# Four graph-attention layers with layer norms: shift rows in bf16, masks on another engine, roots on ScalarE

**Trace summary.** The page is one execution under the profiler, slowest core; times in us unless marked ns, Lnnn a source line. Parts: engine busy times, 40 slices in busy tenths (PEclk is TensorE's granted clock), DMA queues, the critical chain, the costliest instruction groups (busy, mean ns, idle before and its releaser), DMA issues.

```text
span 393.3 us, 6127 instructions; the slowest of 8 cores (385.5 to 393.3 us)
## 1 busy us (share of the span) xinstructions
PE 314.6 (80%) x2162; PEld 159.0 (40%) x2162; DVE 298.0 (76%) x669; ACT 232.0 (59%) x367; POOL 58.3 (15%) x89
## 2 busy tenths in 40 slices
PE   1296898997975689999897766996968889989960
PEld 0132222331321357777675533795433323333320
DVE  0199899989687689999998846334797978786666
ACT  1053688795751478888583215571558768786640
POOL 8320022315426000000104200001100000001103
PEclk9999899998995999999999856898999989999995
DMA  6995000000005800000000000000023030100001
GB/s 133 200 179 91 1 2 1 2 0 1 2 0 83 132 0 2 2 2 2 2 1 3 1 0 0 2 2 0 5 50 121 0 109 2 54 1 2 0 0 53
DMA packets 11065, 12.23 MB, mean 31 GB/s; under 512 B 4438, under 2 KB 6870, under 8 KB 11036
## 3 DMA queue, kind: packets, MB, share of 16 engines
q0 software_dynamic: 3456, 6.29, 10.3%
q1 hardware_dynamic: 7580, 5.56, 5.2%
HBM read 17.47 MB, written 0.66 MB: 46 GB/s over the span
## 4 chain that ended last, share of the span: by engine, by line
PE 52%; DVE 28%; issue 9%; ACT 5%; DMA 4%; POOL 1%; SPq 0%; POOLq 0%; DVEq 0%; ACTq 0%
PE ps L908 7%; PE ps L898 5%; PE ps L1050 5%; PE ps L918 4%; DVE vf L1244 4%; DMA arena<-in_brow 4%; DVE arena L1320 4%; PE ps L794 4%; PE ps L1019 3%; PE ps L994 3%; DVE ks L1186 3%; PE ps L816 3%; PE ps L825 2%; PE ps L1061 2%; PE ps L836 2%
## 5 line engine op out<-in xcount | busy, mean ns | idle before, releaser
L673 ACT ACTIVATE arena<-mask_n,cols 128x512 f32<-128x512 f32 x38 | 27.2, 721 | 28.3 <-DVE mask_n L1499 28.2
L1404 DVE CUSTOM_DVE_ANT_0 arena<-ps,mask_n 128x1024 f32<-128x1024 f32 x32 | 39.0, 1218 | 3.4 <-PE ps L898 3.2
L794 PE MATMUL ps<-xT,wts 128*32 128x512 f32 x224 | 35.4, 675 | 6.3 <-DVE ks L1186 2.6
L642 ACT ACTIVATE arena<-arena,shmx 128x1024 f32<-128x1024 f32 x32 | 36.8, 1148 | 5.9 <-DVE shmx L1404 5.1
L1320 DVE SCALAR_TENSOR_TENSOR arena<-ps,mask_t 128x1024 f32<-128x1024 f32 x32 | 38.1, 1214 | 0.1
L580 ACT ACTIVATE arena<-arena 128x1024 f32<-128x1024 f32 x32 | 32.2, 1046 | 8.1 <-DVE arena L1320 8.1
L1050 PE MATMUL ps<-arena,v 128*33 128x512 f32 x128 | 34.0, 616 | 0.0
L908 PE MATMUL ps<-ident,arena 128*128 128x128 f32 x256 | 33.7, 274 | 0.3 <-ACT arena L619 0.3
L908 PEld LDWEIGHTS ps<-ident,arena 128*128 128x128 f32 x256 | 29.3, 140 | 5.9 <-issue 2.1
L816 PE MATMUL ps<-qs,ks 128*128 128x512 f32 x64 | 24.4, 466 | 7.8 <-DVE arena L1320 6.0
L994 PE MATMUL ps<-mask_t,ident_b 128*128 128x512 bf16 x72 | 28.6, 397 | 1.9 <-ACT ps L660 1.9
(11 more groups left out here) (152 smaller groups left out, 606.8 us busy)
## 6 DMA issues: line engine op xcount, KB each, us to landing
mask_t<-in_adj_t POOLq DMA_DIRECT2D x16, 256.0 KB, 11.6
adj_n<-in_adj_n POOLq DMA_DIRECT2D x8, 256.0 KB, 19.7
qs<-row_d SPq DMA_DIRECT2D x3, 512.0 KB, 4.8
ks<-row_d SPq DMA_DIRECT2D x3, 512.0 KB, 4.0
x<-in_x SPq DMA_DIRECT2D x2, 256.0 KB, 8.2
out<-x SPq DMA_DIRECT2D x2, 256.0 KB, 2.2
wts<-in_wts SPq DMA_DIRECT2D x1, 448.0 KB, 20.0
arena<-in_brow SPq DMA_DIRECT2D x1, 256.0 KB, 14.8
```

Source lines behind the costliest of these rows:

```text
L642: act.activation(prob1[:, n % RING1, :], prob1[:, n % RING1, :], ACT.Exp, scale=-1.0, bias=shmx[:, n % 4:n % 4 + 1], accum_out=den[:, n:n ...
L673: act.activation(prob[:, r, :], src, ACT.Exp, bias=bias).then_inc(s_exp[layer], 1)
L794: mm = pe.matmul(ps[D * r:D * r + D, head_bank(stage, e), :], wts[:, weights(stage, name), D * h:D * h + D], xT[:, cut(c)], start=True, st ...
L1404: dve.tensor_tensor_reduce(prob1[:, n % RING1, :], pf[:, 2 * (n % 2) * HALF:(2 * (n % 2) + 2) * HALF], mask_n[:, i, :], 1.0, -LEAST, ALU.a ...
```

**Starting point.**

| | value |
|---|---|
| time, median of three runs | 395.56 us (395.15 to 396.34) |
| the profiled execution's own time | 395.05 us |
| its span on the slowest core | 393.3 us |
| TensorE, matmuls | 314.6 us busy, 80% |
| VectorE | 298.0 us busy, 76% |
| ScalarE | 232.0 us busy, 59% |
| GpSimd | 58.3 us busy, 15% |
| chain that ended last | TensorE 52%, VectorE 28%, issue 9%, ScalarE 5% |
| granted TensorE clock, slowest core | 0.925 |

**Task.**

```python
# layer 2 (one head) and layer 3 (four heads, same form)
Wh = h @ W
s_i, s_j = Wh @ a1, Wh @ a2                      # query term, key term
e = leaky_relu(s_i[:, None] + s_j[None, :], 0.2)
e = where(mask, e, -inf)       # layer 2: adj > 0 or the diagonal
                               # layer 3: adj > 0, else -9e15 (a row with no neighbour averages all nodes)
h = elu(softmax(e) @ Wh)
x = layernorm(x + h)           # (y - mean) / sqrt(var + 1e-5)
```

**Patch.** Layers 2 and 3: the query term (0.2 times s_i) was added through two float32r rows, a rounded and a remainder one, beside the row of the negated shift. It is now folded into the shift, which is held as two bf16 rows (a rounded value and a remainder); `sel` and the rows become bf16, and the matmuls, copies and DMAs of the query rows go. A row of layer 3 without neighbours was recognised by a count of masked keys (16 matmuls and a comparison); now the maximum that the shift search has found is compared (`alone`), and GpSimd spreads the mean of the values with it. The masks of layers 2 and 3 are made by GpSimd instead of VectorE. The roots of most variances are taken by ScalarE (exp of -0.5 log) instead of GpSimd's power. ELU with the residual takes three operations instead of four. The transposes of layer 2's first normed half come behind its last weighing, and `half_scaled` and `turn_back` of layer 3 two tiles later.

```diff
-        rowst = sb("rowst", [P, NODES], F32R)
+        rowst = sb("rowst", [PLACED, 2, NODES], BF16)
+        parts = sb("parts", [P, 2, BLOCKS, PLACED], BF16)
+        alone = sb("alone", [P, BLOCKS])
+        vtot = sb("vtot", [P, F])
...
             def place_shift(n, c):
                 sp.wait_ge(s_shift[3], 2 * n + c + 1)
                 for it in blocks(c):
-                    sp.dma_start(rows_of[3][n][ROW_SHIFT:ROW_SHIFT + 1, it * P:(it + 1) * P].bitcast(F32),
-                                 nshift[:, n % 2, it:it + 1]).then_inc(s_place[n][c], 16)
-            sp.wait_ge(s_half[2], 2)
-            sp.wait_ge(s_zero, 1)
+                    for at in (0, LOW):
+                        sp.dma_start(rowst[at:at + 1, n % 2, it * P:(it + 1) * P], parts[:, n % 2, it, at:at + 1]
+                                     ).then_inc(s_place[n][c], 16)
...
             for j in range(BLOCKS):
+                pool.wait_ge(s_mask1, j + 1)
+                pool.tensor_scalar(adj_n[:, j, :], adj_n[:, j, :], 0.0, -BIG, ALU.is_le, ALU.mult).then_inc(s_mask3, 1)
+            pool.wait_ge(s_at_again, 16 * BLOCKS)
+            for j in range(BLOCKS):
+                pool.tensor_scalar(mask_t[:, j, :], mask_t[:, j, :], 0.0, -BIG, ALU.is_le, ALU.mult).then_inc(s_mask2, 1)
+            for j in range(BLOCKS):
                 pool.wait_ge(s_mask2, j + 1)
                 pool.tensor_tensor(diag_t[:, j, :], mask_t[:, j, j * P:(j + 1) * P], anti[:, :], ALU.mult).then_inc(s_diag, 1)
-            power(2, "", 1)
-            pool.wait_ge(s_s1, UNITS1)
-            pool.memset(qs[:, 3, :].bitcast(F32), 0.0).then_inc(s_zero, 1)
+            power(2, "", 0)
+            pool.wait_ge(s_vtot, 1)
             for c in range(2):
-                power(3, "", c)
-            pool.wait_ge(s_spare, 2)
+                pool.wait_ge(s_alone, c + 1)
+                for it in blocks(c):
+                    pool.tensor_scalar(spare[:, it, :], vtot[:, :], alone[:, it:it + 1], None, ALU.mult).then_inc(s_spare, 1)
+            pool.wait_ge(s_spare, BLOCKS)
...
-            def rows_high(stage, c):
-                act.wait_ge(s_ev["row_ps"], ev("row_ps", stage, c))
-                act.wait_ge(s_sel, 5)
-                for at in (ROW_HIGH, ROW_LOW):
-                    ins = act.activation(rowst[at:at + 1, cut(c)], ps[at:at + 1, bank_of(stage, c, "row"), :], ACT.Copy, scale=SLOPE)
-                ins.then_inc(s_ev["row"], 1)
...
-                act.activation(by_half(neg, c), by_half(cs, c), ACT.Exp).then_inc(s_ev["ex"], 1)
-                act.wait_ge(s_ev["ex"], ev("ex", stage, c))
-                act.activation(by_half(neg, c), by_half(neg, c), ACT.Relu, scale=-1.0, bias=unit[:, 0:1]
-                               ).then_inc(s_ev["e"], 1)
+                act.activation(by_half(neg, c), by_half(cs, c), ACT.Exp).then_inc(s_ev["e"], 1)
+            logs_taken = [0]
+            def root(stage, name, c):
+                k = 0 if name else 1
+                r = rstd[:, k, c * IB:(c + 1) * IB]
+                act.wait_ge(s_ev["var" + name], ev("var" + name, stage, c))
+                act.activation(r, mv[:, k, c * IB:(c + 1) * IB, 1], ACT.Ln, bias=eps[:, 0:1]).then_inc(s_logs, 1)
+                logs_taken[0] += 1
+                act.wait_ge(s_logs, logs_taken[0])
+                act.activation(r, r, ACT.Exp, scale=-0.5).then_inc(s_ev["rstd" + name], 1)
...
                 for s in range(total):
+                    if layer == 2 and s == ELU3:
+                        below_zero(3, 0)
                     exps(s)
...
             heads(2)
-            below_zero(3, 0)
+            root(3, "", 0)
             turned(3, 0)
             below_zero(3, 1)
             spread_queries(3, 0)
-            rows_high(3, 0)
+            root(3, "", 1)
             keep_values(3, 0)
...
-            def query_rows(stage, c):
-                for at in (ROW_HIGH, ROW_LOW):
-                    mm = pe.matmul(ps[at:at + 1, bank_of(stage, c, "row"), :], aa[:, stage - 2, 0:1], xT[:, cut(c)],
-                                   start=True, stop=True, skip_group_check=True)
-                mm.then_inc(s_ev["row_ps"], 1)
...
-                    mm = pe.matmul(ps[ROW_SHIFT:ROW_SHIFT + 1, bank_of(layer, c, "place"), k * P:(k + 1) * P],
-                                   nshift[:, 0, it:it + 1], ident[:, :], start=True, stop=True, skip_group_check=True)
+                    mm = pe.matmul(ps[0:PLACED, bank_of(layer, c, "place"), k * P:(k + 1) * P],
+                                   parts[:, 0, it, :], ident_b[:, :], start=True, stop=True, skip_group_check=True)
...
-                    pe.matmul(ps[:, r, :], sel[:, :], rows_of[layer][n][:, cut(c)], start=False, stop=True, skip_group_check=True
+                    pe.matmul(ps[:, r, :], sel[:, :], rowst[:, n % 2, cut(c)], start=False, stop=True, skip_group_check=True
...
-                def fall_back(c):
-                    pe.wait_ge(s_empty, 1)
+                def sum_values():
                     pe.wait_ge(s_ev["vsum"], ev("vsum", 3, 1))
-                    pe.wait_ge(s_placed[3], 2)
-                    for k, it in enumerate(blocks(c)):
-                        mm = pe.matmul(ps[:, 5 - c, k * P:(k + 1) * P], empty[:, it * P:(it + 1) * P], vsum[:, :],
-                                       start=True, stop=True, skip_group_check=True)
-                    mm.then_inc(s_spare_ps, 1)
+                    for r in range(H):
+                        mm = pe.matmul(ps[D * r:D * r + D, 5, 0:F], ones_f[:, :], vsum[:, :], start=True, stop=True,
+                                       skip_group_check=True)
+                    mm.then_inc(s_vtot_ps, 1)
...
                     if layer == 3:
-                        if s - FALLBACK_AT in (0, 1):
-                            fall_back(s - FALLBACK_AT)
+                        if s == FALLBACK_AT:
+                            sum_values()
                         if e >= 0 and e % 2 == 1:
                             weigh_pair(e - 1)
-                        if e >= BLOCKS and e % BLOCKS == 1:
+                        if e >= BLOCKS and e % BLOCKS == 3:
                             turn_back((e - BLOCKS) // TILES, (e - BLOCKS) % TILES // BLOCKS)
-                    if layer == 2 and s == total + lag - 2:
-                        turn_x(3, 0)
...
             heads(2)
+            turn_x(3, 0)
             pe.wait_ge(s_exp[2], TILES)
             spread_term(3, 0, 1, "keys")
             spread_term(3, 0, 0, "si")
-            query_rows(3, 0)
             term_columns(3, 0)
             values(3, 0)
             heads_rows(0)
-            pe.wait_ge(s_half[2], 2)
-            for c in range(2):
-                for j in range(BLOCKS):
-                    mm = pe.matmul(ps[:, 4 + c, :], ones_b[:, :], mask_t[:, j, cut(c)], start=j == 0, stop=j == BLOCKS - 1)
-            mm.then_inc(s_cnt, 1)
             pe.wait_ge(s_ev["si"], ev("si", 3, 0))
             turn_x(3, 1)
-            pe.wait_ge(s_empty, 1)
...
                 link(dve.scalar_tensor_tensor(shift[:, at], best, LEAST, query, ALU.max, ALU.add))
-                dve.scalar_tensor_tensor(nshift[:, n % 2, at], shift[:, at], SLOPE, shift[:, at], ALU.mult, ALU.max
-                                         ).then_inc(s_shift[layer], 1)
+                high, low = parts[:, n % 2, at, 0], parts[:, n % 2, at, LOW]
+                dve.scalar_tensor_tensor(high, best, SLOPE, shift[:, at], ALU.mult, ALU.max)
+                link(dve.scalar_tensor_tensor(most[:, at], best, SLOPE, shift[:, at], ALU.mult, ALU.max))
+                dve.tensor_tensor(low, most[:, at], high, ALU.subtract).then_inc(s_shift[layer], 1)
                 dve.wait_ge(s_shift[layer], 2 * n + c + 1)
+                if layer == 3 and n == 0:
+                    dve.tensor_scalar(alone[:, at], best, -0.5 * BIG, None, ALU.is_le).then_inc(s_alone, 1)
...
+                if stage == 4:
+                    dve.wait_ge(s_fallen, c + 1)
+                done("u", stage, c, dve.scalar_tensor_tensor(by_half(w, c), by_half(cs, c), 0.0, x, ALU.max, ALU.add))
                 dve.wait_ge(s_ev["e"], ev("e", stage, c))
-                link(dve.scalar_tensor_tensor(by_half(w, c), by_half(cs, c), 0.0, by_half(neg, c), ALU.max, ALU.subtract))
-                done("y", stage, c, dve.tensor_tensor(by_half(w, c), by_half(w, c), x, ALU.add))
+                done("y", stage, c, dve.scalar_tensor_tensor(by_half(w, c), by_half(neg, c), 1.0, by_half(w, c), ALU.min, ALU.add))
...
-                if n == UNITS1 + 1:
-                    dve.wait_ge(s_at_again, 16 * BLOCKS)
-                    for j in range(BLOCKS):
-                        dve.tensor_scalar(mask_t[:, j, :], mask_t[:, j, :], 0.0, -BIG, ALU.is_le, ALU.mult).then_inc(s_mask2, 1)
-                if n == UNITS1 + 4:
-                    for j in range(BLOCKS):
-                        dve.tensor_scalar(adj_n[:, j, :], adj_n[:, j, :], 0.0, -BIG, ALU.is_le, ALU.mult).then_inc(s_mask3, 1)
...
```

(132 more changed lines are left out.)

6 lines of the change are left out of this document (removed).

**After the run.** New time over old: 1.1085, so slower.

The changed kernel takes 437.78 us (median of four runs, 434.38 to 440.46) against 395.95 us of the kernel before in the same rounds: the ratio is 1.1085, with a 95% interval of 1.0974 to 1.1196. The medians given here are of all executions of a kernel, the ratios only of those that did not fall into the chip's slower state. The change costs 42 us, and no core is spared: the profiled spans run from 416.5 to 439.0 us, and the granted clock of TensorE from 0.83 to 0.87, where the kernel before had 385.5 to 393.3 us and 0.92 to 0.94.

What follows compares the result with a forecast made beforehand. The prediction took hand-overs between stages, more than one busy engine, to bound the kernel. Savings of 4 + 3 + 3 + 3.5 + 3 less 2 us made 14.5 us, so 381 us, range 374 to 389.

Steps and rivals of the forecast that it cites:

- twice as many tiny placing DMAs: Layer 3's shift rows: the doubled small DMAs should land within half a head; no time was set against them.
- The strongest way to slower: Layer 1's start: GpSimd's first masks collide with VectorE's eight, 2.5 us each, 20 us in all, 401 us; slower 0.06.
- End of layer 1: GpSimd takes VectorE's eight mask operations off the chain, so the last context matmuls wait less; saving 4 us.
- Opening of layer 2: Shifts placed by four bf16 matmuls, second half's query rows and VectorE step gone; saving 3 us after longer shift search.
- Layer 2 and the ELU and root of its first half: Layer 2's end: exponential ahead of the last tile, transposes behind the last weighing no longer delay its matmuls; saving 3 us.
- Into layer 3: Removing count matmuls and VectorE's test saves 3.5 us; query rows, row copies and fallback matmuls another 2 us.
- Layer 3 itself: Two more small VectorE operations in each of layer 3's shift searches cost about 2 us on a nearly bound engine.
- The last roots: The last roots were to save 1 us.

**Why the prediction was wrong.**

The change folds the query term into two bf16 shift rows, drops the count, and moves masks, roots and transposes. It was forecast at 381 us (374 to 389), faster with a chance of 0.90; it takes 437.78 us where the kernel before takes 395.95.

**The main cause.** The shift rows of layer 3's heads 1 to 3 are placed by DMAs that gather 128 single elements from 128 partitions into one row. The change made them 48 for 24, and of 2 bytes an element for 4. They landed 10.1 us after issue in the median and 18.0 at worst, where the kernel before had 2.0. TensorE waited 22 us for them, and came back from the waits at half clock. The proof is the run that changed only the elements moved: with the bf16 values in slots of 4 bytes, still 48 DMAs, they landed in 2.1 us, and the kernel took 389.85 us. Without any placing of heads 1 to 3 it took 386.16 us. So of the 51.6 us that the placing costs, the slots give back 47.9, and the 3.7 that are left are hardly clear of the noise (the ratios to the kernel before are 0.9812 and 0.9773, and their intervals overlap).

It took both, the narrow elements and the double number. With 24 DMAs of 2 bytes, the remainder row left out, TensorE waited 1.8 us, and the kernel took 0.9883 of the time of the kernel before, some 391 us. DMAs of 2 bytes landed some 1.8 us apart and were issued 0.6 us apart, so each further one landed later.

**The step that failed.** Against the gains the prediction set "twice as many tiny placing DMAs, which should land within half a head". It saw the number double, gave it nothing in the sum, and had no word on the width that was halved. Half a head of layer 3 takes some 10.5 us; the eight DMAs of head 1's first half took 22.5 us from the first issue to the last landing, with those of the second half among them. That term decided the outcome. With 24 DMAs of 2 bytes the landing was 5.0 us, with 48 it was 10.1. With 4 bytes, in two kernels that held the rows in float32r, it was 2.1 for either number. By the Trainium skill, page "DMA: Bandwidth & Descriptors", section "Specifications", transfers under 512 bytes are done as read-modify-write. Both widths lie far below that bound, and they land 2.1 and 10.1 us after issue. The traces show when the elements land, but not what the 2-byte ones wait for; that cause stays open. So does whether it is their width or their spacing in the row, as the slots changed both.

**The wait costs more than its length.** On the slowest cores, the two halves of heads in layer 3 that end in the waits take 21 us longer in the changed kernel than in the one with 4-byte slots, and the four that run at half clock behind them 30 us. From 367 to 421 us the granted clock was 0.50 (1.2 of 2.4 GHz) with TensorE busy in 53.67 of 54 us. By the section "What's actually happening" of the page "TensorE: Matmul & The Clock Gate" of the Trainium skill, throttled is the default state and activity releases it. The trace agrees in the fall behind the waits; the 54 us of busy TensorE at 0.50 don't fit the second half of that sentence. The prediction had no term for the clock. Since the kernel without placing had the same bf16 rows of 33 partitions and a clock of 1.00 from 306 to 360 us, it wasn't the new operands that lowered it.

**The strongest way to slower** was named as GpSimd's masks colliding with VectorE's at the start of layer 1, at 20 us. The collision is there, but small: VectorE's eight masks took 3.61 us instead of 2.90, and the gap behind them took that up. Later, while GpSimd made its masks, three short VectorE operations took 1.01, 0.93 and 0.84 us where the kernel before has 0.16, 0.23 and 0.16. GpSimd's masks were under-priced, at 2.5 us each, and took 3.7, 59.5 us in all, but they ended at 183.4 us, long before layer 2.

**The gains, one by one.** The kernel with 4-byte slots shows what the rest of the change is worth: 396.37 - 389.85 = 6.5 us, against 14.5 forecast.
- End of layer 1, forecast 4 us: right for the stretch itself, but 0.7 us in the end. From VectorE's last copy of probabilities to the residual addition of layer 1's second half, 11.1 us became 7.1. TensorE no longer waits 2.4 us for VectorE there, and its last context matmuls run at 1.00 where they ran at 0.54 behind that wait (1.95 us for 3.49). But that copy comes 3.3 us later in the changed kernel. Of these, 1.2 us were there before VectorE began layer 1's masks, and the three short VectorE operations that ran long while GpSimd made its masks account for the other 2.
- Opening of layer 2, forecast 3 us: from that addition to the first tiles' placed row, 15.65 us became 13.5.
- Layer 2 and the ELU and root of its first half, forecast 3 us: from there to the half's statistics, 31.4 us became 27.0. From there to the second half's statistics, 10.9 us became 9.25. Both together are 6.0 us, more than forecast.
- Into layer 3, forecast 3.5 us for the count and 2 for query rows, their copies and the fallback matmuls: nothing. From the second half's statistics to the first tile of layer 3, 14.2 us became 14.8. The sixteen count matmuls had kept TensorE busy; the granted clock was 1.00 from 280 to 290 us with them and is 0.50 in the changed kernel. The projections behind them, which took 1.13, 0.95 and 1.02 us on TensorE, now take 2.07, 1.71 and 1.88. In these three the half clock takes back 2.6 us of the 3.57 that the count had cost. That the missing matmuls are why the clock is low there was not tested by a run of its own.
- Layer 3 itself, forecast 2 us dearer in the shift searches: from the first tile to the last it takes 82.8 us before and 84.2 with 4-byte slots.
- The last roots, forecast 1 us: nothing. Behind the last tile the kernel before needs 17.4 us, the one with 4-byte slots 18.5.

Up to the mask matmul that opens layer 3 (292.88 us before, 284.53 changed) the changed kernel was 8.4 us ahead. So the gains were over-priced too: the kernel with 4-byte slots still lies 9 us above the forecast of 381.

**What to carry to other kernels.**

When a row is narrowed to bf16, look at who moves it. A DMA of single elements may be far slower in 2 bytes than in 4, and a slot of 4 bytes with a bf16 value in it costs the engines nothing that can be seen here. Compare the pace at which transfers land with the pace at which they are issued, as a backlog makes each one later than the last. Price a late transfer with the clock behind it: here 21 us of waiting went with 30 us more at half clock. And matmuls that look like pure cost before a run of dependent small ones may be what holds the clock up; take them out of the sum only after asking at which clock the rest will run.

**What the runs showed of the hardware.**

DMAs of 128 single elements from 128 partitions into one partition's row, issued some 0.6 us apart: 2.1 us to landing in 4-byte elements with 24 or 48 of them, 5.0 us (24) and 10.1 us (48) in 2-byte elements. Eight of the latter, issued together, landed some 1.8 us apart.

The half clock of TensorE can outlast a busy stretch: 54 us at 0.50 with 53.67 us of matmuls in the changed kernel. The two kernels that held the shift rows in float32r, one with 48 placing DMAs and one with 24, took 406.91 and 409.54 us, 17 and 20 more than the one with 4-byte slots. Their clock from 215 to 262 us was 0.53 and 0.55 on the slowest cores and 0.71 on most others, while the kernel with 4-byte slots had 0.75 on its slowest and 0.75 to 0.85 on all. That the float32r rows cost the time by way of the clock is read from the traces alone.

GpSimd takes 3.7 us for a comparison and product over 128x1024 in bf16, against 0.36 us on VectorE for the same form, eight of which took 2.90 us as layer 1's masks before. While it did, some short VectorE operations ran long: a 128x4 one took 1.01 us for 0.16, a 128x128 copy 0.93 for 0.23; others of the same form kept their time.
